# Image patches read in place by the embedding's matmuls of a two-lane vision tower

## The chip, the cores and the metric

The program runs on one core of one Trainium2 chip. The metric is the time of one launch on the device, in microseconds (us). Before the change the median of 3 runs is 5488.51 us (5484.39 to 5494.68).

## The reference, cut to what matters

64 images of 3 x 224 x 224 numbers go through a patch embedding (a convolution of 16 x 16 pixels with a step of 16, 128 channels out), two transformer layers and a retention block (the "tower"). After it come two mixture-of-experts layers with an attention between them. All of it is computed in float32. The change touches only the embedding:

```python
def _patch_embed(images, conv_w, conv_b, cls_token, pos_emb):
    y = conv_general_dilated(images, conv_w, window_strides=(16, 16), padding='VALID', ...)
    patches = (y + conv_b[None, :, None, None]).reshape(B, 128, -1).transpose(0, 2, 1)   # 196 patches an image
    return concatenate([cls, patches], axis=1) + pos_emb
```

## The kernel before, in words

**Work and lanes.** The images are taken in 32 pairs. A pair is 2 x 198 token columns (N = 396; C = 99 is a quarter of it). Two lanes, 0 and 1, each hold one pair and four of the eight PSUM banks. Every engine walks one list of steps, `order`, in which the steps of both lanes are interleaved; a string of digits in `TURNS` says whose step comes next. Each engine does its part of a step in that order and waits on semaphores, so an instruction that waits holds back everything that stands behind it on its engine.

**Bodies.** The tower is a row of bodies of some 235 us with a barrier behind each: one body from `TURNS["first"]`, 14 turns of a loop and one more body from `TURNS["loop"]`, and one from `TURNS["last"]`. In a loop body lane 0 starts a new pair (first half: embedding, norm, first layer) and takes it through the second half, while lane 1 finishes its pair's second half and then starts a new one. So the order of a loop body has `("tail", 0, 0)` and `("embed", 0)` near its start and, past the middle, this stretch (packing steps left out):

```
heads(0,1,8)  tail(1,0)  heads(0,1,9)  embed(1)  norm(1,0,0)  heads(0,1,10)  proj(0,1)  norm(0,3,0)  norm(1,0,1)
```

**Images.** `load_images` (L388) issues 12 transfers of SyncE's queue that bring one pair into the one buffer `img`: 128 partitions hold 16 pixel rows of 3 channels, twice, the second copy moved by 8 pixels. Partition lines hold 2 images x 14 x 224 pixels. The weights `wp` are laid out so that 8 matmuls, one for each px of 0 to 7, sum the whole patch; the pixels that belong to one px lie 16 numbers (64 bytes) apart. Before the change GpSimd copies them together: `pack_piece` (L401) copies 392 numbers of each partition from `img` to `packed`, eight pieces for a pair, as the steps `("pack", L, k)` of the order. `embed` (L579) then multiplies `packed[:, px, :]`, which is contiguous. `packed` and `img` together are a double buffer: the next pair lands in `img` while `packed` is read.

**SyncE's queue in a loop body** (L506 to L536), in this order: the 12 loads for lane 1's next pair; 16 transfers that blank rows for the mixture; a wait until lane 0's eight pieces are packed (`pack_done`); the 12 loads for lane 0's next pair; then for each of the two finished pairs ("tails") a store of `h_row` to `h_rows` (L521) and one of `x1_row` to `x1_rows` (L524), each a transfer of 99 partitions x 512 numbers; then the waits that end the body.

**Tails.** `tail(L, 0)` takes a finished pair's result: TensorE transposes it, ScalarE copies it to the single buffer `h_row`, VectorE takes its statistics, GpSimd their roots. In the second tail of a body ScalarE waits, ahead of that copy, until both stores of the first tail have landed:

```python
def tail(L, part):                      # ScalarE
    lane, t = lanes[L], tail_turn(L)
    if part == 0:
        act.wait_ge(t_mm, t + 1)
        if t:
            act.wait_ge(rows_stored, 32 * t)
        keep(h_row[:, :, :].rearrange("p c d -> p (c d)"), ps[0:C, lane.bank, :], t_row)
```

The names of the rows: `xa` a lane's tokens, `ha` their norm, `shared` a lane's scratch (softmax terms, attention output), `rec` the reciprocals of the softmax sums, `rs` and `two_rs` roots of norms, `ps` PSUM.

Of the kernel before, what the change touches and what calls it, by code (L numbers as in the profile page):

```python
# [17 lines left out]
PATCH = 16  # L18
SIDE = 14
PATCHES = SIDE * SIDE  # L20
# [22 lines left out]
PACKS = PATCH // 2  # L43
# [59 lines left out]
def just_tail(lane):  # L103
# [3 lines left out]

TURNS = {
    "loop": 
        "1100011020100210210101211201001101010110110100101011010101101201010100110100201001012010101000011010"  # L110
        "10101000010101100103131303001011010100101010111101001010301100101111113010101101310103101000",
    "first": 
        "2200202002000000002100200002100100100013031010001010010000100000101000000130300310100010101000001011"
        "01010110003010013100300101010000",
    "last": "111111011111111111111111111111111111111111101110111011111111",
}

# [72 lines left out]
def tower(nc, x, w, out):  # L190
# [13 lines left out]
    with ExitStack() as ctx:  # L204
# [104 lines left out]
        with ExitStack() as phase:  # L309
# [8 lines left out]

            big = {name: sba("w_" + name, list(w[name].shape)) for name in TOWER}
            img = sba("img", [128, 2, SIDE, SIDE * PATCH])  # L320
            packed = sba("packed", [128, PACKS, 2 * PATCHES])
            blank = sba("blank", [128, BLANK_ROWS, ROW])

            def make_lane(k):
# [43 lines left out]
                return lane  # L368

            lanes = (make_lane(0), make_lane(1))  # L370
            img_loaded, pack_done, rows_stored, scattered, blanked = (
                sem(n) for n in ("img_loaded", "pack_done", "rows_stored", "scattered", "blanked"))


            h_row, x1_row = (sba(n, [C, 4, D]) for n in ("h_row", "x1_row"))
# [16 lines left out]
            def blank_rows(engine, turn):  # L392
                for m in range(2):
                    for e in range(EXPERTS):
                        rows = slot_rows[m][bass.ds(turn * BLANK + e * CAP, BLANK), :].rearrange("(a r) d -> a (r d)", r=BLANK_ROWS)
                        engine.dma_start(rows, blank[0:BLANK // BLANK_ROWS, :, :].rearrange("p r d -> p (r d)"))\
                            .then_inc(blanked, 16)

            def pack_piece(pool, px):

                return pool.tensor_copy(packed[:, px, :].rearrange("p (b i j) -> p (b i) j", b=2, i=SIDE),  # L401
                                        img[:, :, :, px::PATCH].rearrange("p b i j -> p (b i) j"))

            with nc.Block(no_gpsimd_drain=True) as block:
                loaded, preset = scattered, rows_stored

                @block.sync
                def _(sp):
                    for name in SMALL:
                        sp.dma_start(small[name][:], w[name]).then_inc(loaded, 16)  # L410
                    for name in TOWER:
                        sp.dma_start(big[name][:], w[name]).then_inc(loaded, 16)
                    sp.wait_ge(preset, 1)
                    load_images(sp, 0)
                    sp.wait_ge(loaded, 16 * (len(SMALL) + len(TOWER)))
                    sp.wait_ge(img_loaded, 192)

                @block.vector
                def _(dve):
                    dve.memset(img[:], 0.0).then_inc(preset, 1)  # L420
                    dve.memset(blank[:], 0.0).then_inc(preset, 1)
                    dve.wait_ge(loaded, 16 * (len(SMALL) + len(TOWER)))
                    dve.wait_ge(preset, 2)
                    dve.tensor_scalar(blank[:, :, D], small["row_no"][:, 0:1].to_broadcast([D, BLANK_ROWS]), 0.0, 1.0 * NOWHERE,
                                      ALU.mult, ALU.add).then_inc(preset, 1)

# [12 lines left out]
                def _(act):  # L439

                    act.wait_ge(preset, 3)
                    blank_rows(act, 0)
                    for m in range(2):
                        act.dma_start(slot_groups[m][GROUPS:, :], blank[:, 0:ROW_GROUP, :].rearrange("p r d -> p (r d)"))\
                            .then_inc(blanked, 16)
                    act.wait_ge(blanked, 16 * (2 * EXPERTS + 2))

                @block.gpsimd
                def _(pool):
                    pool.memset(neg_half[:], -0.5)  # L450
                    pool.memset(pick.before[:, 0, :].bitcast(F32), 0.0)
                    for lane in lanes:
                        pool.memset(lane.mp[:], 0.0)
                        pool.memset(lane.rv2[:], 0.0)
                        pool.memset(lane.vp[:], 1.0)
                    pool.wait_ge(img_loaded, 192)
                    for px in range(PACKS):
                        pack_piece(pool, px)

            clear(nc, sems)  # L460
            nc.all_engine_barrier()  # L461
# [1 line left out]
            def body(turns, plan, tails, pair_next, blank_next=None):  # L463
# [13 lines left out]
                chains = []  # L477
                for L in range(2):
# [4 lines left out]
                    if 0 not in plan[L] and tails[L] is not None:  # L483
                        chain += just_tail(L)
                    chains.append(chain)
                chains += [[("pack", L, k) for k in range(PACKS)] if 0 in plan[L] else [] for L in range(2)]
                order = in_turns(chains, turns)

                order = [step for step in order if step[0] != "pack" or pair_next[1 - step[1]] is not None]

                def norm_io(L, n):

# [13 lines left out]
                with nc.Block(no_gpsimd_drain=True) as block:  # L506

                    @block.sync
                    def _(sp):

                        if pair_next[1] is not None:
                            load_images(sp, pair_next[1])
                        if blank_next is not None:
                            blank_rows(sp, blank_next)
                        if pair_next[0] is not None:
                            sp.wait_ge(pack_done, PACKS)
                            load_images(sp, pair_next[0])
                        for L in range(2):
                            if tails[L] is not None:
                                sp.wait_ge(t_row, tail_turn(L) + 1)  # L520
                                sp.dma_start(h_rows[rows_of(tails[L]), :], h_row[:, :, :].rearrange("p c d -> p (c d)"))\  # L521
                                    .then_inc(rows_stored, 16)
                                sp.wait_ge(t_x1, 4 * (tail_turn(L) + 1))
                                sp.dma_start(x1_rows[rows_of(tails[L]), :], x1_row[:, :, :].rearrange("p c d -> p (c d)"))\  # L524
                                    .then_inc(rows_stored, 16)
                        stored = 32 * sum(t is not None for t in tails)
                        if stored:
                            sp.wait_ge(rows_stored, stored)
                        packed_pairs = sum(0 in plan[1 - k] and pair_next[k] is not None for k in range(2))
                        if packed_pairs:  # L530
                            sp.wait_ge(pack_done, PACKS * packed_pairs)
                        images = 192 * sum(p is not None for p in pair_next)
                        if images:
                            sp.wait_ge(img_loaded, images)
                        if blank_next is not None:
                            sp.wait_ge(blanked, 16 * 2 * EXPERTS)  # L536

                    @block.tensor
                    def _(pe):
# [32 lines left out]
                        def embed(L):  # L572
                            lane = lanes[L]
                            if L == 1:
                                pe.wait_ge(pack_done, PACKS)
                            if plan[L][0] == 1:
                                pe.wait_ge(lane.a_done, 1)
                            for px in range(PACKS):
                                mm = pe.matmul(ps[:, lane.bank + 3, 0:2 * PATCHES], big["wp"][:, px * D:(px + 1) * D],  # L579
                                               packed[:, px, :], start=(px == 0), stop=(px == PACKS - 1))  # L580
                            mm.then_inc(lane.embed_mm, 1)

                        def qkv(L, i, part):
# [483 lines left out]
                    def _(pool):  # L1067
# [10 lines left out]
                                                 lane.rs[:, 0:4 * groups].unsqueeze(2).to_broadcast([C, 4 * groups, D // groups]))\  # L1078
                                    .then_inc(lane.group_spread, 1)

                        def pack(L, k):

                            pool.wait_ge(img_loaded, 192 * (L + 1))
                            pool.wait_ge(lanes[L].embed_mm, 1)
                            pack_piece(pool, k).then_inc(pack_done, 1)

                        def tail(L, part):
                            t = tail_turn(L)
                            if part == 0:
# [7 lines left out]
                                pool.wait_ge(t_xn, 4 * (t + 1))  # L1097
                                pick_scatter(pool, pick, t, 0, xn_row, scattered)

                        walk(order, {"norm": norm, "pack": pack, "tail": tail})  # L1100
                        turns = sum(t is not None for t in tails)
                        if turns:
                            pool.wait_ge(scattered, 128 * turns)
# [876 lines left out]
```

## Time and profile before

| | |
|---|---|
| median of 3 runs | 5488.51 us |
| the profiled execution, its time | 5484.56 us |
| its span in the trace | 5482.8 us |
| mean granted TensorE clock | 0.818 of full speed |
| busy: TensorE matmuls, VectorE, GpSimd, ScalarE | 4464.1, 3132.9, 1862.7, 1596.9 us |

The span is the time from the first to the last instruction. Busy shares are averages over stages with different limits: the tower takes the first 70% of the span, the mixtures and the attention the rest. In a timeline, a row is a run of alike instructions on one engine: start, length, engine, line, operation, out<-in, how many, and in brackets how long the engine had been idle and what ended that.

### The profile page before, as it was taken

The numbers are of one execution on the slowest core, as the hardware profiler recorded it, in microseconds if no ns is written. First come the engines' busy times: TensorE is split into PE (matmuls) and PEld (weight loads), VectorE is DVE, ScalarE is ACT, GpSimd is POOL, SyncE is SP. The second block draws the span as 40 slices with busy tenths as digits, with TensorE's granted clock in tenths as the row PEclk, the third lists the DMA queues.
The fourth block names the chain that finished last, engine by engine and source line by source line (L and its number), as shares of the span: only waits on it lengthen the run. The fifth ranks groups of instructions, "written<-read, shape, count | busy, mean of one in ns | idle before, by whom it ended". The sixth has DMA issues, their size and how long they took to land. (4 is left out here: it accounts for less than half of the span.)

```text
span 5482.8 us, 97563 instructions
## 1 busy us (share of the span) xinstructions
PE 4464.1 (81%) x38160; PEld 2977.7 (54%) x38160; DVE 3132.9 (57%) x8850; ACT 1596.9 (29%) x3262; POOL 1862.7 (34%) x1952
## 2 busy tenths in 40 slices
PE   3797888889888888888888798888599868786991
PEld 2454555545555555555545455554389846664881
DVE  1455555545555554555555555555344399996776
ACT  1232232223223222222323232222155422222440
POOL 1122222222222222222222312221245557777671
PEclk8878787877888877788977877787599988888995
DMA  7133121413312142221314222110055432211666
GB/s 184 16 77 76 27 71 27 91 25 75 76 27 71 27 91 46 56 74 27 75 23 91 67 36 73 27 25 8 12 168 165 144 114 74 66 46 39 192 199 215
DMA packets 248157, 414.79 MB, mean 76 GB/s; under 512 B 39852, under 2 KB 147262, under 8 KB 247678
## 3 DMA queue, kind: packets, MB, share of 16 engines
q1 hardware_dynamic: 193054, 337.64, 25.9%
q0 software_dynamic: 39168, 56.80, 3.3%
q10 hardware_dynamic: 15456, 13.76, 0.7%
q8 instruction: 325, 5.32, 0.4%
q14 instruction: 154, 1.26, 0.1%
HBM read 216.74 MB, written 191.24 MB: 74 GB/s over the span
## 5 line engine op out<-in xcount | busy, mean ns | idle before, releaser
L779 ACT ACTIVATE shared<-ps 99x396 f32<-99x396 f32 (+1 forms) x1472 | 661.8, 500 | 1498.1 <-PE ps L618 859.6
L1073 POOL TENSOR_TENSOR rs<-eps,neg_half 99x4 f32<-99x4 f32 (+1 forms) x224 | 371.4, 1658 | 1864.7 <-DVE eps L876 1863.6
L936 DVE TENSOR_REDUCE mp<-ps 99x4 f32<-99x788 f32 x512 | 468.6, 970 | 125.4 <-PE ps L618 123.9
L1230 POOL DMA_INDIRECT done_rows<-m_o,m_to_row x456 | 440.9, 967 | 288.5 <-DVE m_o L1399 167.4
L1287 PEld LDWEIGHTS ps<-m_wt,m_g 128*128 128x128 f32 x2736 | 370.3, 191 | 46.0 <-DVE m_g L1391 10.8
L1287 PE MATMUL ps<-m_wt,m_g 128*128 128x128 f32 x2736 | 378.8, 275 | 0.7 <-DVE m_g L1391 0.6
L618 PE MATMUL ps<-kst,qst 64*99 64x198 f32 x2048 | 254.9, 367 | 144.7 <-DVE mp L936 96.5
L661 PE MATMUL ps<-shared,vp 99*32 99x198 f32 (+1 forms) x4096 | 347.5, 419 | 17.7 <-ACT shared L779 17.6
L1012 DVE TENSOR_TENSOR shared<-ps,w_decay 99x396 f32<-99x396 f32 (+1 forms) x512 | 211.0, 461 | 254.0 <-PE ps L750 253.5
L305 POOL DMA_INDIRECT slot_rows<-xn_row,slot x256 | 254.9, 996 | 216.7 <-DVE slot L299 146.9
L618 PE MATMUL ps<-qst,kst 64*99 64x198 f32 x2048 | 316.9, 349 | 14.2 <-ACT shared L779 10.1
L618 PEld LDWEIGHTS ps<-qst,kst 64*99 64x99 f32 x2048 | 210.2, 212 | 206.1 <-issue 96.7
L618 PEld LDWEIGHTS ps<-kst,qst 64*99 64x99 f32 x2048 | 175.3, 232 | 255.8 <-DVE mp L936 181.3
L305 POOL DMA_INDIRECT slot_rows<-b_z_row,b_slot x256 | 273.8, 1069 | 90.7 <-issue 83.6
L555 PE MATMUL ps<-w_stat_all,shared 128*99 128x99 f32 x1536 | 198.4, 278 | 123.3 <-issue 80.7
L555 PEld LDWEIGHTS ps<-w_stat_all,shared 128*99 128x99 f32 x1536 | 171.4, 185 | 195.9 <-issue 95.3
L1091 POOL TENSOR_TENSOR two_rs<-two_eps,neg_half 99x8 f32<-99x8 f32 x32 | 52.4, 1637 | 643.8 <-DVE two_eps L1043 643.7
L401 POOL COPY packed<-img 128x392 f32<-128x392 f32 x256 | 210.9, 848 | 150.5 <-DMA img<-x_dram 128.2
L779 ACT ACTIVATE shared<-xa 128x396 f32<-128x396 f32 x160 | 85.3, 533 | 564.6 <-DVE xa L899 189.2
L568 PE MATMUL ps<-w_ident,rs 99*32 99x99 f32 x6144 | 200.7, 283 | 58.6 <-POOL rs L1073 58.2
L579 PE MATMUL ps<-packed,w_wp 128*128 128x392 f32 x512 | 194.3, 536 | 65.2 <-PEq L461 65.2
L750 PE MATMUL ps<-shared 32*99 32x396 f32 (+1 forms) x1024 | 215.6, 605 | 35.1 <-issue 35.1
(271 smaller groups left out, 9081.4 us busy)
## 6 DMA issues: line engine op xcount, KB each, us to landing
slot_rows<-blank SPq DMA_DIRECT2D x240, 412.5 KB
img<-x_dram SPq DMA_DIRECT2D x192, 196.0 KB
img<-x_dram SPq DMA_DIRECT2D x192, 189.0 KB
m_wt<-WM_dram SPq DMA_DIRECT2D x57, 578.0 KB
m_xrow<-slot_rows SPq DMA_DIRECT2D x114, 264.0 KB, 3.9
m_wt<-WM_dram SPq DMA_DIRECT2D x57, 450.0 KB, 3.5
b_back<-done_rows SPq DMA_DIRECT2D x64, 198.0 KB
c_back<-done_rows SPq DMA_DIRECT2D x64, 198.0 KB
```

Of the source, the lines that this page charges most:

```text
L305: pool.indirect_dma_start(slot_rows[m], bass.IndirectOffsetOnAxis(ap=p.slot[:, 2 * c + k:2 * c + k + 1], axis=0), rows[:, c, :], None).the ...
L401: return pool.tensor_copy(packed[:, px, :].rearrange("p (b i j) -> p (b i) j", b=2, i=SIDE), img[:, :, :, px::PATCH].rearrange("p b i j -> ...
L555: mm = pe.matmul(ps[0:C, bank_s, c * width:(c + 1) * width], lane.sq[:, chunk(c)], rhs, start=True, stop=True)
L618: mm = pe.matmul(ps[0:C, lane.bank + bank, t * TP:(t + 1) * TP], left[r, 2 * four + t, left_cols], right[r, 2 * four + t, right_cols], sta ...
L661: mm = pe.matmul(ps[32 * h:32 * h + 32, lane.bank + 2 + four, b * TP:(b + 1) * TP], lane.vp[0:rows, at:at + 32], lane.pt[0:rows, (u - 1) % ...
L750: pe.matmul(ps[0:C, lane.bank + k % 3, 0:2 * width].rearrange("p (h t) -> p h t", h=2), lane.t1[rows, chunk(2 * b + kk)], lane.qeo[rows, : ...
L779: act.activation(dst, src, func, bias=bias, scale=scale).then_inc(done, 1)
L936: dve.tensor_reduce(m, ps[0:C, at:at + 2, 0:2 * TP].rearrange("p n (h t) -> p n h t", h=2)[:, :, :, 0:T], AX.X, ALU.max, negate=True).then ...
L1012: dve.tensor_tensor(lane.rt[:, k % 3, :, 0:width], ps[0:C, lane.bank + k % 3, 0:2 * width].rearrange("p (h t) -> p h t", h=2), decay[:, st ...
L1073: pool.tensor_tensor(lane.rs[:, 0:4 * groups], lane.eps[:, 0:4 * groups], neg_half[:, 0:4 * groups], ALU.pow).then_inc(lane.rsqrt, 1)
L1230: pool.indirect_dma_start(done_rows, bass.IndirectOffsetOnAxis(ap=to_row[:, j, c:c + 1], axis=0), o[:, j % OUT_RING, c, :], None)\
L1287: mm = pe.matmul(ps[:, 6 + j % 2, c * D:(c + 1) * D], g[:, j % 2, n, c * D:(c + 1) * D], wt[:, j % RING, at_down + n * D:at_down + (n + 1) ...
```

## The change

It drops the buffer `packed`, the semaphore `pack_done` and every packing step; the matmuls of `embed` read `img` with a step of 16 numbers. The digits 2 and 3 (packing) are taken out of `TURNS`; the order of all other steps stays as it was. The waits that `pack_done` gave are put on other semaphores.

```diff
 TURNS = {
-    "loop": "1100011020100210210101211201001101..."   (192 steps)
+    "loop": "1100011001001010101110100110101011..."   (176 steps)
...
-            packed = sba("packed", [128, PACKS, 2 * PATCHES])
...
-                    pool.wait_ge(img_loaded, 192)
-                    for px in range(PACKS):
-                        pack_piece(pool, px)
...
                     def _(sp):
                         if pair_next[1] is not None:
+                            if 0 in plan[0]:
+                                sp.wait_ge(lanes[0].embed_mm, 1)
                             load_images(sp, pair_next[1])
                         if blank_next is not None:
                             blank_rows(sp, blank_next)
                         if pair_next[0] is not None:
-                            sp.wait_ge(pack_done, PACKS)
+                            sp.wait_ge(lanes[1].embed_mm, 1)
                             load_images(sp, pair_next[0])
...
-                        if packed_pairs:
-                            sp.wait_ge(pack_done, PACKS * packed_pairs)
...
                         def embed(L):
                             if L == 1:
-                                pe.wait_ge(pack_done, PACKS)
+                                pe.wait_ge(img_loaded, 192)
...
                             for px in range(PACKS):
                                 mm = pe.matmul(ps[:, lane.bank + 3, 0:2 * PATCHES], big["wp"][:, px * D:(px + 1) * D],
-                                               packed[:, px, :], start=(px == 0), stop=(px == PACKS - 1))
+                                               img[:, :, :, px::PATCH].rearrange("p b i j -> p (b i) j"), start=(px == 0), stop=(px == PACKS - 1))
...
-                        def pack(L, k):
-                            pool.wait_ge(img_loaded, 192 * (L + 1))
-                            pool.wait_ge(lanes[L].embed_mm, 1)
-                            pack_piece(pool, k).then_inc(pack_done, 1)
```

## Rows read from the trace of the kernel before

**Rows 1.** The page, part 2: 40 equal slices of the span, busy tenths and granted clock.

```profile
PE   3797888889888888888888798888599868786991
...
PEclk8878787877888877788977877787599988888995
```

**Rows 2.** The page, part 5: the packing and the embedding's matmuls.

```profile
L401 POOL COPY packed<-img 128x392 f32<-128x392 f32 x256 | 210.9, 848 | 150.5 <-DMA img<-x_dram 128.2
...
L579 PE MATMUL ps<-packed,w_wp 128*128 128x392 f32 x512 | 194.3, 536 | 65.2 <-PEq L461 65.2
```

**Rows 3.** Timeline of GpSimd around a loop body's second embedding.

```profile
644.20 3.23 POOL L401 COPY packed<-img 128x392 f32<-128x392 f32 x4 [1.50 <-PE ps L579]
647.48 1.01 POOL L1073 TENSOR_TENSOR rs<-eps,neg_half 99x4 f32<-99x4 f32 x1
```

**Rows 4.** Timeline of SyncE's queue, the same body.

```profile
492.19 9.12 SPq L388 DMA_DIRECT2D img<-x_dram  x12
...
590.00 6.20 SPq L388 DMA_DIRECT2D img<-x_dram  x12
596.40 1.00 SPq L521 DMA_DIRECT2D h_rows<-h_row  x1
597.50 0.64 SPq L524 DMA_DIRECT2D x_rows<-x_row  x1
```

**Rows 5.** DMA issues: transfer, how many, KB each.

```profile
img<-x_dram SPq DMA_DIRECT2D x192, 196.0 KB
img<-x_dram SPq DMA_DIRECT2D x192, 189.0 KB
```

**Rows 6.** Stretches behind that load: us, busy of PE, PEld, DVE, ACT, POOL, PEclk, DMA, GB/s.

```profile
590.00:609.50 19.50, 14.88 (x125) 9.83 (x127) 13.99 (x24) 5.60 (x13) 6.04 (x2) 0.73 1.10 123
609.50:611.50 2.00, 2.00 (x14) 0.59 (x7) 1.21 (x2) 0.00 (x0) 0.00 (x0) 0.50 0.65 186
611.50:613.00 1.50, 1.50 (x7) 0.99 (x7) 0.88 (x3) 0.00 (x0) 0.00 (x0) 0.50 0.08 22
```

**Rows 7.** Timeline of ScalarE, the same body.

```profile
638.26 0.60 ACT L779 ACTIVATE h_row<-ps 99x512 f32<-99x512 f32 x1
644.70 0.53 ACT L779 ACTIVATE shared<-xa 128x396 f32<-128x396 f32 x1 [5.85 <-DVE xa L899]
```

**Rows 8.** Timeline of TensorE, the same body.

```profile
633.20 1.55 PE L679 MATMUL ps<-rec,w_unsum 128*32 128x99 f32 x32
...
638.53 5.53 PE L579 MATMUL ps<-packed,w_wp 128*128 128x392 f32 x16
643.99 0.89 PE L679 MATMUL ps<-rec,w_unsum 128*32 128x99 f32 x32
```

**Rows 9.** Timeline of VectorE, the same body.

```profile
640.90 0.77 DVE L944 RECIPROCAL rec<-ps 128x99 f32<-128x99 f32 x1
```

**Rows 10.** Stretches behind a barrier and behind the embedding, columns as in rows 6.

```profile
494.00:500.00 6.00, 4.37 (x16) 3.42 (x17) 1.32 (x9) 0.60 (x1) 1.01 (x1) 0.51 0.96 122
...
644.00:650.00 6.00, 4.14 (x53) 2.88 (x52) 3.16 (x10) 1.07 (x2) 5.29 (x6) 1.00 0.00 0
```

**Rows 11.** A stretch at the end of the preparation, columns as in rows 6.

```profile
62.00:64.00 2.00, 0.00 (x0) 0.00 (x0) 0.00 (x0) 0.00 (x0) 0.00 (x0) 1.00 0.45 167
```

**Rows 12.** First body: timelines of VectorE, GpSimd and TensorE.

```profile
73.05 0.57 DVE L899 TENSOR_TENSOR xa<-ps,w_pos 128x392 f32<-128x392 f32 x1 [7.66 <-PE ps L579]
75.21 0.16 DVE L876 TENSOR_SCALAR eps<-ps 99x4 f32<-99x4 f32 x1 [1.60 <-PE ps L555]
...
86.56 2.38 POOL L401 COPY packed<-img 128x392 f32<-128x392 f32 x3 [33.98 <-DMA img<-x_dram]
89.00 1.05 POOL L1073 TENSOR_TENSOR rs<-eps,neg_half 99x4 f32<-99x4 f32 x1
...
112.42 6.35 PE L579 MATMUL ps<-packed,w_wp 128*128 128x392 f32 x16
```

**Rows 13.** The instructions that read `packed`: ns of one (least, median, most), starts, form.

```profile
L579 PE MATMUL ps<-packed,w_wp x512: 492/492/1022, 65.2 to 3740.2; 128*128 128x392 f32 x171
```

More of the change, by code:

```diff
@@ L109 @@
     "loop":
-        "1100011020100210210101211201001101010110110100101011010101101201010100110100201001012010101000011010"
-        "10101000010101100103131303001011010100101010111101001010301100101111113010101101310103101000",
+        "1100011001001010101110100110101011011010010101101010110101010100110100010010101010100001101010101000"
+        "0101011001011000101101010010101011110100101001100101111110101011011010101000",
     "first":
-        "2200202002000000002100200002100100100013031010001010010000100000101000000130300310100010101000001011"
-        "01010110003010013100300101010000",
+        "0000000000000100000010010010001010100010100100001000001010000001000101000101010000010110101011000010"
+        "0110000101010000",
     "last": "111111011111111111111111111111111111111111101110111011111111",
@@ L370, in tower @@
             lanes = (make_lane(0), make_lane(1))
-            img_loaded, pack_done, rows_stored, scattered, blanked = (
-                sem(n) for n in ("img_loaded", "pack_done", "rows_stored", "scattered", "blanked"))
+            img_loaded, rows_stored, scattered, blanked = (
+                sem(n) for n in ("img_loaded", "rows_stored", "scattered", "blanked"))
             h_row, x1_row = (sba(n, [C, 4, D]) for n in ("h_row", "x1_row"))
@@ L397, in blank_rows @@
                             .then_inc(blanked, 16)
-            def pack_piece(pool, px):
-                return pool.tensor_copy(packed[:, px, :].rearrange("p (b i j) -> p (b i) j", b=2, i=SIDE),
-                                        img[:, :, :, px::PATCH].rearrange("p b i j -> p (b i) j"))
             with nc.Block(no_gpsimd_drain=True) as block:
@@ L485, in body @@
                     chains.append(chain)
-                chains += [[("pack", L, k) for k in range(PACKS)] if 0 in plan[L] else [] for L in range(2)]
                 order = in_turns(chains, turns)
-                order = [step for step in order if step[0] != "pack" or pair_next[1 - step[1]] is not None]
                 def norm_io(L, n):
@@ L528, in _ @@
                             sp.wait_ge(rows_stored, stored)
-                        packed_pairs = sum(0 in plan[1 - k] and pair_next[k] is not None for k in range(2))
-                        if packed_pairs:
-                            sp.wait_ge(pack_done, PACKS * packed_pairs)
                         images = 192 * sum(p is not None for p in pair_next)
@@ L1098, in tail @@
                                 pick_scatter(pool, pick, t, 0, xn_row, scattered)
-                        walk(order, {"norm": norm, "pack": pack, "tail": tail})
+                        walk(order, {"norm": norm, "tail": tail})
                         turns = sum(t is not None for t in tails)
```

## The prediction

> **What bounds the kernel now.** I read the page first. Its slices [rows 1] show the tower (the first 28 of 40) with TensorE at eight or nine tenths and its clock mostly at 7 to 8 tenths; the change touches nothing behind it. In a body no engine is full for long: two chains share the engines in a fixed order, and what counts is which wait ends last at each step. The groups by cost [rows 2] show what the change works on: 256 packing copies on GpSimd, 848 ns each, 210.9 us in all, and 512 matmul records of the embedding (16 for a pair: each of the 8 matmuls is two). GpSimd is busy a third of the span, so its 210.9 us are worth something only where a piece stands in front of a root or holds back a matmul. Therefore I read timelines of one loop body around the second embedding, by engine, next.
>
> **Packing goes.** The most crowded place is behind `embed(1)`: four pieces run from 644.20 to 647.43, and the root of a norm starts at 647.48 [rows 3]. The root needs a square of ScalarE that starts at 644.70 (below), then matmuls and an operation of VectorE, which fill most of the time up to 647.4, so I take 0; if all four pieces held it, 3.2 us a body. Elsewhere pieces run while GpSimd would be idle. The cover is the wait for VectorE's statistics, which stays. So in the loop the removal itself is worth 0, at most 3.2 x 15 = 48 us.
>
> **Loads move, and stores behind them.** This is the part I think decides. SyncE's queue is served in order: at 590.00 the 12 loads for lane 0's next pair, at 596.40 and 597.50 the two stores of the first tail [rows 4]. Before the change they go when lane 0's eighth piece is packed, here at about 589.9. After it, the same loads wait for `embed_mm` of lane 1, and the two stores, though their data have long been ready, stand behind that wait. Lane 1's chain has `tail(1,0)` ahead of `embed(1)`, and there ScalarE waits for exactly these two stores before it may overwrite `h_row`. Before, they had landed some 26 us earlier; afterwards they can't start until the embedding that comes behind that tail is done.
>
> How long do they take? The 12 loads carry 6 x 196 + 6 x 189 KB, 2.37 MB [rows 5]. From 590.00 to 609.50 the transfers run at 123 GB/s, that is 2.40 MB, the loads and little else. Only then comes a burst at 186 GB/s, and by 611.50 it is quiet but for 22 GB/s [rows 6]. So the stores land behind the loads, 21.5 us after the first load was issued (23.0 at most). [...]
>
> Now the clock of one body. ScalarE copies `h_row` at 638.26, and its next work, a square, is at 644.70 [rows 7]. TensorE runs `embed(1)` from 638.53 to 644.06 and then `unsum` at 643.99 [rows 8], for which VectorE's reciprocal at 640.90 (0.77 us) had long been ready [rows 9]. After the change:
> - the embedding still ends at 644.06 (nothing ahead of it waits for the blocked copy: its input has landed, and `heads(0,1,9)` needs ScalarE's work of the step before the tail);
> - the loads start at about 644.2; the stores have landed at 644.2 + 21.5 = 665.7, and with some 0.5 us for the semaphore ScalarE copies at 666.2 instead of 638.26;
> - VectorE's part of the tail stands ahead of its reciprocal of `heads(0,1,9)`, so it waits too. The reciprocal ends 3.41 us behind the start of the copy, as it does now (641.67 - 638.26), at 669.6. `unsum` starts then instead of 643.99: **25.6 us later**. The embedding used to cover 2.3 us of the 27.9, hence the difference.
> - Both lanes' chains pass here, lane 1 by its square, lane 0 by `unsum`, so nothing else can fill the hole. The hole is one of the end of the body too: nothing later has slack for 25 us.
>
> TensorE is idle in it. Behind the 6 us of a barrier the granted clock is 0.51 for the next 6 us, while it is 1.00 from 644 to 650 now [rows 10]. `unsum` takes 1.55 us at the low level and 0.89 at the high one [rows 8]. The 4.14 us of matmuls of that stretch [rows 10] would double at the lower level if all were on the path; they share it with VectorE, so I take 2.5 us, between 0 and 5.
>
> That is 25.6 + 2.5 = 28.1 us in each of the 14 turns of the loop, 393 us. The body behind the loop has no loads for lane 0 (`pair_next[0]` is None), so its stores go at once: 0. The last body loads nothing.
>
> **Loads for lane 1** now wait for `embed(0)`. Now they start at 492.19 [rows 4], at the start of the body; then they start some 12 us later (an estimate: 5.5 us for the embedding [rows 8] and as much for the barrier's wake and the tail ahead of it), take about 20 us, and the blanks follow. They are needed at `embed(1)`, over 100 us on: 0, and the blanks are waited for only at the end.
>
> **Preparation.** Its eight pieces (8 x 0.85 us) go, but transfers still run at 167 GB/s until shortly before 64 us [rows 11] and the barrier waits for them: 0.
>
> **First body.** Here the removal gains. The first norm of lane 0 has its statistics at 75.37, but its root runs at 89.00, because three pieces stand ahead of it and wait for the second pair's images until 86.56 [rows 12]. Without them the root runs 13.6 us earlier. The second pair's loads then start when `embed(0)` ends, at about 73.0, and land within 21.5 us (the loads of rows 6 with the stores behind them), at 94.5; `embed(1)` would be reached at 112.42 - 13.6 = 98.8 [rows 12], so it doesn't wait. Gain 13.6 us.
>
> **The stepped read.** No matmul of this trace reads with a step, so I bound it. [...] Below: nothing; the step can't make it faster. Above: the only row with this step is GpSimd's copy, 848 ns for 392 numbers [rows 2]; at that rate an embedding takes 8.2 us more. The middle is a read at half the pace, like the embedding's records at the low clock, at most 1022 ns instead of 492 [rows 13]: 5.4 us more. [...]
>
> **Sum.** 5484.6 + 393 - 13.6 = 5864 us on the profiled execution. The median is 4 us above that execution, so I forecast 5868 us, 6.9% slower. With the bounds of the terms (26 to 31 us a body) it is 5825 to 5910.
>
> **Rivals.**
> - **B, the stepped read costs double**: 32 embeddings x 5.4 us, all of them on the path (those of lane 1 lie ahead of the loads that ScalarE waits for; those of lane 0 hold TensorE's next matmul): +172, about 6040 us. For it: nothing shows a free stepped read. [...]
> - **C, the stores slip in beside the loads.** They are issued within 8.1 us of the first load [rows 4]. Then ScalarE goes at some 652.4, `unsum` is 11.9 us late, with the clock 14 us: 14 x 14 - 13.6, about 5670. Against: the burst behind the loads [rows 6].
> - **D, faster: the stores are off the path**, and packing had held roots back. It decides if lane 1's embedding ends over 22 us ahead of ScalarE's copy, say because TensorE runs that far ahead. Then only gains are left: 13.6 us, and up to 48 in the bodies, 5427 to 5475. Against: `embed(1)` is two steps behind `tail(1,0)` in one order for all engines, and TensorE ends it 5.8 us behind the copy now [rows 7, 8].
>
> **Chances.** My case 0.60, B 0.26, C 0.05, D 0.05, the rest (a longer hole, or images late in the first bodies) 0.04. A measurement of this kernel can tell about 0.2% (11 us) from no change. Faster holds D, 0.05; within 0.2% is 0.02, taken from the rest; slower 0.93. My case's own range is 5825 to 5910; the range given reaches to B, 5815 to 6045, and leaves out C and D.
>
> **What would show it.** ScalarE's second `h_row` copy of a loop body some 28 us behind TensorE's transposes, released by the stores; a hole of about 25 us in TensorE's timeline behind `embed(1)` in 14 bodies and none in the fifteenth; the stores about 22 us behind the embedding. The embedding's records at 492 ns for my case, near 820 for B. The first body's root at about 75.4. A loop body of 235 us now would become 263. If bodies are 235 us or less, the step on the stores is wrong, and I'd look at ScalarE's wait first.

## The result and the profile after

| | before | after |
|---|---|---|
| median of 3 runs | 5488.51 us | 6059.51 us (6055.99 to 6073.87) |
| ratio of the runs | | 1.105, 95% interval 1.102 to 1.108 |
| span of the profiled execution | 5482.8 us | 6057.7 us |
| mean granted TensorE clock | 0.818 | 0.792 |

The change costs 571 us, 10.4%. I had forecast 5868 us with a range up to 6045: the direction was right and the time lies outside the range. The hole that I had put into each turn of the loop is there, and rival B, the stepped read at half the pace, came true on top of it.

The page after: the clock's row of [rows 1], the matmuls of [rows 2], and a group of VectorE whose idle time was 57.4 us before:

```profile
PEclk8778786868777777868778777878769988889896
...
L566 PE MATMUL ps<-img,w_wp 128*128 128x392 f32 x512 | 344.1, 839 | 65.2 <-PEq L452 65.2
...
L1019 DVE BATCH_NORM_STATS2 bn<-h_row 99x6 f32<-99x128 f32 x128 | 27.9, 281 | 525.8 <-ACT h_row L766 525.8
```

The embedding's matmuls (L566) last 839 ns in the mean where they lasted 536 [rows 2]. VectorE's first operation of a tail (L1019) has been idle for 525.8 us ahead of its 128 instances, all of it behind ScalarE's copy of `h_row`. Who waited for whom, ScalarE (us in all, times, longest), and the embedding's records as in [rows 13]:

```profile
ACT h_row L766 <- DMA x_rows<-x_row: 470.6, 14, 34.5
...
L566 PE MATMUL ps<-img,w_wp x512: 833/834/1022, 65.2 to 4305.4; 128*128 128x392 f32 x171
```

14 waits of 33.6 us each (470.6 / 14) for the store of `x1_row`: one in each turn of the loop, as forecast. The second turn of the loop, the counterpart of [rows 3, 4, 7, 8, 9], the timelines of SyncE's queue, ScalarE, TensorE, VectorE and GpSimd:

```profile
702.09 6.17 SPq L387 DMA_DIRECT2D img<-x_dram  x12
708.46 1.22 SPq L511 DMA_DIRECT2D h_rows<-h_row  x1
709.78 0.61 SPq L514 DMA_DIRECT2D x_rows<-x_row  x1
...
724.31 0.60 ACT L766 ACTIVATE h_row<-ps 99x512 f32<-99x512 f32 x1 [33.54 <-DMA x_rows<-x_row]
728.24 0.53 ACT L766 ACTIVATE shared<-xa 128x396 f32<-128x396 f32 x1 [3.33 <-DVE xa L886]
...
691.13 10.77 PE L566 MATMUL ps<-img,w_wp 128*128 128x392 f32 x16
727.78 1.55 PE L666 MATMUL ps<-rec,w_unsum 128*32 128x99 f32 x32 [25.88 <-DVE rec L931]
729.26 3.00 PE L675 MATMUL ps<-shared,w_wo 128*128 128x396 f32 x4
...
726.95 0.77 DVE L931 RECIPROCAL rec<-ps 128x99 f32<-128x99 f32 x1
...
733.51 1.01 POOL L1060 TENSOR_TENSOR rs<-eps,neg_half 99x4 f32<-99x4 f32 x1 [4.75 <-DVE eps L863]
```

The embedding takes 10.77 us instead of 5.53. The loads start 0.2 us behind its end (701.90), the stores 6.4 and 7.7 us after them, and ScalarE's copy, ready at 690.77 (724.31 less its 33.54 us of waiting), runs at 724.31. TensorE stands still for 25.88 us behind the embedding, until VectorE's reciprocal.

Stretches behind the load, columns as in rows 6, and behind the hole, the counterpart of [rows 10]:

```profile
702.00:721.50 19.50, 0.00 (x0) 0.00 (x0) 0.00 (x0) 0.00 (x0) 0.00 (x0) 0.59 1.09 122
721.50:723.50 2.00, 0.00 (x0) 0.00 (x0) 0.00 (x0) 0.00 (x0) 0.00 (x0) 0.50 0.63 186
723.50:725.00 1.50, 0.00 (x0) 0.00 (x0) 0.06 (x1) 0.60 (x1) 0.00 (x0) 0.50 0.02 8
725.00:731.00 6.00, 3.22 (x35) 2.29 (x36) 3.60 (x16) 0.53 (x1) 1.64 (x1) 0.50 0.10 34
```

122 GB/s for 19.5 us, the burst at 186 GB/s behind it, then quiet: the figures of [rows 6] again, with every engine at 0 until ScalarE's copy. Then the clock is 0.50 from 725 to 731, and `unsum` takes 1.55 us.

First body, the counterpart of [rows 12], GpSimd and TensorE:

```profile
79.18 1.04 POOL L1060 TENSOR_TENSOR rs<-eps,neg_half 99x4 f32<-99x4 f32 x1 [73.66 <-DVE eps L863]
...
65.21 10.85 PE L566 MATMUL ps<-img,w_wp 128*128 128x392 f32 x16 [65.21 <-PEq L452]
...
102.61 10.76 PE L566 MATMUL ps<-img,w_wp 128*128 128x392 f32 x16
...
118.00:125.00 7.00, 7.00 (x87) 3.99 (x84) 0.78 (x1) 4.45 (x10) 0.00 (x0) 0.50 0.99 230
```

The root runs 9.8 us earlier than 89.00, and `embed(1)` starts 9.8 us earlier than 112.42.

**Where the 571 us are.** I mark the bodies by the starts of ScalarE's copy of `h_row`. A turn has two of them, so the first and the 29th are those of the first tails in the first turn and in the body behind the loop, and the 14 turns lie between. In the profiled executions the 14 turns take 3333.5 us before and 3882.5 after: 549 us more, 39.2 a turn. What is ahead of the first turn grows by 5.0 us (259.9 to 264.9), and what is behind the last by 20.9.

### The profile page after: what moved, and what is told of

Same layout as the page of the kernel before. It is cut to its first block and busy times, and to the rows that moved or that the text cites. A ratio compares the mean times of both kernels' runs of the same rounds, so it can differ in the third digit from the quotient of the medians.

```text
span 6057.7 us, 97045 instructions
## 1 busy us (share of the span) xinstructions
PE 4700.0 (78%) x38160; PEld 3043.0 (50%) x38160; DVE 3133.6 (52%) x8850; ACT 1595.9 (26%) x3262; POOL 1657.4 (27%) x1696
## 5 line engine op out<-in xcount | busy, mean ns | idle before, releaser
L666 PE MATMUL ps<-rec,w_unsum 128*32 128x99 f32 x4096 | 143.7, 294 | 370.1 <-DVE rec L931 366.2
L566 PE MATMUL ps<-img,w_wp 128*128 128x392 f32 x512 | 344.1, 839 | 65.2 <-PEq L452 65.2
L666 PEld LDWEIGHTS ps<-rec,w_unsum 128*32 128x32 f32 x4096 | 117.3, 132 | 422.0 <-DVE rec L931 408.0
L1019 DVE BATCH_NORM_STATS2 bn<-h_row 99x6 f32<-99x128 f32 x128 | 27.9, 281 | 525.8 <-ACT h_row L766 525.8
## 6 DMA issues: line engine op xcount, KB each, us to landing
m_xrow<-slot_rows SPq DMA_DIRECT2D x114, 264.0 KB, 3.7
```

What stands on the lines that cost most here:

```text
L666: mm = pe.matmul(ps[32 * q:32 * q + 32, lane.bank + 2 + four, chunk(c)], big["unsum"][:, c * D + 32 * q:c * D + 32 * q + 32], lane.rec[:, ...
```

## Experiments

The same marks for each kernel, from its profiled execution, beside the median of its runs. The kernel before was run again beside each of the three groups of runs; its median there is given too. These medians lie between 5479.6 and 5500.7 us, so a difference between kernels of different groups carries some 20 us of that. The marks are those of one execution each.

| kernel | median us | before beside it | first mark | 14 turns |
|---|---|---|---|---|
| before | 5488.5 | | 259.9 | 3333.5 |
| after | 6059.5 | | 264.9 | 3882.5 |
| stores first | 5623.6 | 5500.7 | 264.0 | 3455.7 |
| adjacent numbers | 5859.0 | 5500.7 | 254.8 | 3715.6 |
| both | 5445.0 | 5500.7 | 246.8 | 3312.3 |
| before, loads late | 5874.8 | 5500.7 | 268.3 | 3698.6 |
| stores between | 5790.3 | 5479.6 | 259.1 | 3630.7 |
| pieces later in the first body | 5474.9 | 5479.6 | 251.8 | 3323.4 |
| copies for nobody | 5498.0 | 5482.6 | 246.6 | 3346.1 |
| pieces twice | 5519.2 | 5482.6 | 266.6 | 3356.9 |

**1. The stores ahead of the wait.**

```diff
+                        if 0 in plan[1]:
+                            store_tail(0)          # the two waits and stores of the first tail, as they were
                         if pair_next[0] is not None:
                             sp.wait_ge(lanes[1].embed_mm, 1)
                             load_images(sp, pair_next[0])
-                        for L in range(2):
-                            ...
+                        if 0 not in plan[1]:
+                            store_tail(0)
+                        store_tail(1)
```

> The changed kernel with the first tail's two stores put ahead of the wait for embed(1) and of the 12 loads on SyncE's queue. Theory S (stores behind the loads hold ScalarE; the stepped read costs a double apart from that): the hole behind embed(1) goes, 14 x (25.6 + 2.2) = 389 us less than the changed kernel, about 5670 us; ScalarE's copy of h_row waits for no DMA; the embedding's records stay at 834 ns. Rival L (the lost double buffer: images are loaded too late): the loads start where they did, so the time stays near 6058 us.

5623.6 us, ratio to before 1.024 (1.018 to 1.031): 436 us less than the changed kernel. The list of what ended the idle time ahead of the instructions on `h_row` has no transfer any more (first line); the rest is on the embedding and on SyncE's waits:

```profile
  PE ps L752: 98.8, 20
...
PEld ps L571 <- issue: 260.8, 454, 65.8
...
SPq L528 <- DMA img<-x_dram: 172.6, 14, 12.7
SPq L494 <- PEq L494: 1083.3, 17, 121.4
...
L571 PE MATMUL ps<-img,w_wp x512: 833/834/1023, 65.8 to 3875.2; 128*128 128x392 f32 x171
```

The loads start as late as in the changed kernel, behind `embed(1)`, so rival L falls. No idle time ahead of the embedding's weight loads or matmuls (L571) is put down to a transfer ("issue" is time in which the engine waited for nothing that the profile shows). SyncE does wait 12.3 us for the images at the end of each turn (L528), but then longer at the barrier for the other engines (L494), so the late loads are off the path here. The stores' place is worth 436 us, 31 us a turn, where 389 were expected.

**2. 14 adjacent numbers.**

```diff
-                                               img[:, :, :, px::PATCH].rearrange("p b i j -> p (b i) j"), ...
+                                               img[:, :, :, px * SIDE:(px + 1) * SIDE].rearrange("p b i j -> p (b i) j"), ...
```

> The changed kernel with its embedding reading 14 adjacent numbers of each image row instead of every sixteenth (its result is not the embedding of the patches); all waits stay. Theory S: the records return to 492 ns, an embedding to 5.5 us, 32 x 5.4 = 172 us less, about 5885 us; the hole of 25 us in each of 14 bodies stays, 27.9 us less some 0 for the copy's shift. Rival P (the long records come from loads into the same buffer or from the many short runs of 14, not from the step): records stay near 834 ns and the time near 6058 us.

5859.0 us: 200 us less than the changed kernel, where 172 were expected. The instructions that read `img` and the waits of `h_row` (us, times):

```profile
L566 PE MATMUL ps<-img,w_wp x512: 491/492/1022, 66.5 to 4116.8; 128*128 128x392 f32 x171
...
  DMA x_rows<-x_row: 400.4, 14
```

The records are at 492 ns, in the same buffer and with runs of 14, so it is the step that lengthens them. The hole stays: 28.6 us of waiting a turn instead of 33.6, the 5 us less being the shorter embedding. This kernel is my forecast's case, the hole without the price of the step: 5868 was forecast. That it comes within 9 us is partly luck: by experiment 3 the hole is 414 us instead of 393, and the removal of the packing gives 56 instead of 13.6.

**3. Both edits.**

> The two edits together: stores first, and 14 adjacent numbers instead of every sixteenth. Theory S: both costs go and nothing else is left but the removal of the packing: 6058 - 389 - 172 = 5497 us, or 5470 if the first body's 13.6 us are gained as worked out. If packing on GpSimd had held roots back in the bodies (rival D), up to 48 us less: 5425 us.

5445.0 us, ratio to before 0.992 (0.989 to 0.994). So the four kernels make a square: the step costs 179 us without the hole and 200 with it, the hole 414 without the step and 436 with it, and the removal of the packing, with the loads moved, gives back 56 us (33 to 61 by the interval). The sum, -56 + 179 + 436 = 559, is the changed kernel's 6059.5 less the 5500.7 of before beside these runs; against its own runs of before it is 571. Of the first body's 13.6 us, 13.1 are there in this execution (first mark 246.8 instead of 259.9). But the kernel of experiment 2 runs the same instructions up to that mark and reaches it at 254.8, 5.1 us earlier than before. The rest is taken up in experiments 8 to 10.

**4. The kernel before with late loads.**

```diff
                             sp.wait_ge(pack_done, PACKS)
+                            sp.wait_ge(lanes[1].embed_mm, 1)
                             load_images(sp, pair_next[0])
```

> The kernel before, with its packing and contiguous reads, and one more wait on SyncE's queue: the loads of lane 0's next pair wait for lane 1's embed_mm as well. Theory S: the stores are held as in the changed kernel, 14 x 27.8 = 389 us more than before, about 5875 us. Rival (the hole needs the missing double buffer or the longer embedding): near 5488 us, since the images still land over 60 us before they are packed.

5874.8 us, ratio 1.071 (1.065 to 1.078). One wait added to a kernel that still packs and reads contiguous numbers makes the whole hole. Expected were 5875. Some of that closeness is luck: in the profiled execution 8.4 us are ahead of the first mark, where nothing was expected, and the turns give 365 of the 389 us. What ScalarE's copy of `h_row` waited for:

```profile
  DMA x_rows<-x_row: 396.2, 14
```

**5. The stores between the wait and the loads.**

```diff
                         if pair_next[0] is not None:
                             sp.wait_ge(lanes[1].embed_mm, 1)
+                        if 0 in plan[1]:
+                            store_tail(0)
+                        if pair_next[0] is not None:
                             load_images(sp, pair_next[0])
```

> The changed kernel with the first tail's two stores behind the wait for embed(1) but ahead of the 12 loads. Theory S: the wait stays and only the place behind the loads goes: the stores are issued at once and land some 4 to 5 us behind the embedding instead of 22, so 17 us less in each of 14 bodies, 240 us less than the changed kernel, about 5820 us. Rival (the wait for the embedding is what costs, the loads ahead are harmless): near 6058 us. Rival (only the loads matter): near 5624 us, as with the stores first.

5790.3 us, 269 us less than the changed kernel and 167 more than with the stores first. It splits the hole's 436 us: 167 for the wait on the embedding, 269 for the place behind 2.37 MB of loads (240 were expected). Both rivals fall. SyncE's queue and ScalarE's copy in one turn:

```profile
672.95 0.29 SPq L508 DMA_DIRECT2D h_rows<-h_row  x1
673.34 0.30 SPq L511 DMA_DIRECT2D x_rows<-x_row  x1
...
677.33 0.60 ACT L772 ACTIVATE h_row<-ps 99x512 f32<-99x512 f32 x1 [15.68 <-DMA x_rows<-x_row]
```

The second store lands within 3.7 us of its end of issue (673.64), and ScalarE has waited 15.68 us instead of 33.54.

**6. Eight steps in one kernel.**

```diff
+                            def taken(step):
+                                return img[:, :, :, 0:(SIDE - 1) * step + 1:step].rearrange("p b i j -> p (b i) j")
+                            pe.matmul(bank, wp[:, 0*D:1*D], taken(1), start=True, stop=False)
+                            pe.matmul(bank, wp[:, 1*D:2*D], taken(2), start=False, stop=False)
...
+                            mm = pe.matmul(bank, wp[:, 7*D:8*D], taken(16), start=False, stop=True)
```

The lines left out are alike, with steps 3, 4, 5, 8 and 12.

> The stores-first kernel with each of the embedding's 8 matmuls reading img at another step: 1, 2, 3, 4, 5, 8, 12 and 16 numbers of 4 bytes (its result is not the embedding). [...] Rival G (the cost grows with the distance): 492 ns rising step by step to 834 ns at 16. Rival A (any step costs): 834 ns from step 2 on.

One execution: 5587.3 us. One embedding at the high clock (1.00 from 646 to 657), two records a row (the lines stand for steps 1, 2, 3, 4, 5, 8, 12 and 16):

```profile
646.88 0.93 PE L574 MATMUL ps<-img,w_wp 128*128 128x392 f32 x2
647.65 0.87 PE L575 MATMUL ps<-img,w_wp 128*128 128x392 f32 x2
648.36 1.12 PE L576 MATMUL ps<-img,w_wp 128*128 128x392 f32 x2
649.31 1.55 PE L577 MATMUL ps<-img,w_wp 128*128 128x392 f32 x2
650.69 1.50 PE L578 MATMUL ps<-img,w_wp 128*128 128x392 f32 x2
652.01 1.58 PE L579 MATMUL ps<-img,w_wp 128*128 128x392 f32 x2
653.41 1.55 PE L580 MATMUL ps<-img,w_wp 128*128 128x392 f32 x2
654.79 1.50 PE L581 MATMUL ps<-img,w_wp 128*128 128x392 f32 x2
```

From one start to the next, for both records, medians at the high clock: 0.71 us at step 2, 0.95 at 3, 1.38 at 4, 1.32 at 5, 1.40 at 8, 1.37 at 12; two contiguous records of the kernel before take 0.66. So a step of 2 costs 0.05 us a pair, a step of 3 about 0.3, and the price is there in full at step 4, where the numbers lie 16 bytes apart, and doesn't grow with the distance (1.32 to 1.40 us a pair from there to step 12). G and A fall. Only numbers of 4 bytes were tried, so the runs don't tell 16 bytes from four numbers.

**7. The shortened format.**

```diff
+                            def short(step):
+                                return lane.qst[:, :, :].rearrange("p t n -> p (t n)")[:, 0:(2 * PATCHES - 1) * step + 1:step]
+                            pe.matmul(bank, place[:, 0, :], short(1), start=True, stop=False)
+                            pe.matmul(bank, place[:, 1, :], short(2), start=False, stop=False)
+                            pe.matmul(bank, place[:, 2, :], short(4), start=False, stop=False)
...
+                            pe.matmul(bank, wp[:, 5*D:6*D], taken(16), start=False, stop=False)
...
```

> As the kernel of steps, but five of the 8 matmuls multiply in the shortened format (fp32r, one record a matmul instead of two) and read a buffer of that format at steps 1, 2, 4, 1 and 4; the others read img in float32 at steps 1, 16, 1 (its result is not the embedding). [...]

One execution: 5462.9 us. Weight loads (PEld) and matmuls of one embedding (the matmuls are those at steps 2, 4, 1 and, last, 4):

```profile
621.27 0.33 PEld L583 LDWEIGHTS ps<-qst,place_rows 128*128 128x128 f32 x1
621.63 0.31 PEld L584 LDWEIGHTS ps<-qst,place_rows 128*128 128x128 f32 x1
...
621.27 0.54 PE L582 MATMUL ps<-qst,place_rows 128*128 128x392 f32 x1
621.63 0.54 PE L583 MATMUL ps<-qst,place_rows 128*128 128x392 f32 x1
621.99 0.36 PE L584 MATMUL ps<-qst,place_rows 128*128 128x392 f32 x1
...
624.52 0.81 PE L588 MATMUL ps<-qst,place_rows 128*128 128x392 f32 x1
```

The starts at steps 2 and 4 are both 0.36 us apart, and the weight loads between them last 0.31 to 0.33 us, so the weight loads may set the pace there and these rows don't settle what a step costs. At step 4 the shortened matmul of 392 numbers at 621.63 took no more than 0.36 us to the start of the next (621.99), about half of the 0.69 us of a float32 record at that step; yet the last of the embedding, at step 4 too, lasted 0.81 us. What a step of 4 costs in this format is open.

**8. The pieces of the first body behind its first root.**

```diff
     "first":
-        "2200202002000000002100200002100100100013...",
+        "0000000000000222222221000000100100100013...",
```

> The kernel before with one string changed: in the first body the eight pieces of lane 0 stand directly ahead of embed(1), so none stands ahead of the first norm's root. Theory: the root runs at 75.4 us instead of 89.0 and the first body is 13 us shorter, as in the run with both edits (first copy of h_row at 246.8 us instead of 259.9): 13 us less than before, a ratio of 0.9976. If the pieces then hold up embed(1) (images land at about 86.5, eight pieces take 6.8 us, embed(1) is reached at 98.8), the gain is smaller.

5474.9 us against 5479.6, ratio 0.999 (0.997 to 1.001). The root does run early, and all eight pieces then run in a row behind the images:

```profile
74.18 1.05 POOL L1072 TENSOR_TENSOR rs<-eps,neg_half 99x4 f32<-99x4 f32 x1 [22.05 <-DVE eps L875]
85.36 6.32 POOL L400 COPY packed<-img 128x392 f32<-128x392 f32 x8 [10.13 <-DMA img<-x_dram]
```

The first mark moves by 8.1 us in the profiled execution instead of 13, but as a time it can't be told from no change, nor from the 13 us expected. The kernel before spreads over 52 us in its 17 runs beside this one (5457 to 5509), the kernel with both edits over 13 us (5441 to 5454 in 10). The lengths of the turns suggest why: the stretch from ScalarE's second copy of a body to the next body's first takes 94 to 96 us or about 100, and little in between (90.7 for the last). In the profiled execution of before, 6 of the 14 take 99 us or more; with both edits, 2. The kernel before, stretches of such a turn of the long kind (second copy at 638.26), and of a short one (403.34), at the same distance from the copy:

```profile
418.00:424.00 6.00, 6.00 (x25) 3.63 (x25) 5.46 (x28) 2.21 (x5) 0.75 (x4) 1.00 0.00 0
...
653.00:659.00 6.00, 6.00 (x50) 4.32 (x42) 3.60 (x24) 0.41 (x2) 0.71 (x4) 0.50 0.01 3
```

Both turns have the same 724 matmuls between the two copies and run alike for 13 us. Then the granted clock is 1.00 in the one and 0.50 in the other: the matmuls with `w_wg` (L701) start 15.3 us behind the copy in the short one and 17.5 in the long one.

**9. Copies on GpSimd that nobody needs**, in the kernel with both edits, at the places of the old ones.

```diff
+                        def pack(L, k):
+                            pool.tensor_copy(packed[:, k, 0:384].rearrange("p (r j) -> p r j", r=6),
+                                             big["wp"][:, ::PATCH].unsqueeze(1).to_broadcast([128, 6, 64]))
```

> The kernel with both edits (stores first, 14 adjacent numbers) and GpSimd's 16 copies of a loop body put back at their old places in the order, from a constant table at a step of 16 into a buffer that nobody reads, with no wait and no semaphore (the result is not the embedding of the patches). Theory W (the work of the pieces holds something back on GpSimd or wakes the clock's falls): a loop turn grows from 236.6 to about 238 us, the time by 20 to 30 us, to about 5470 us. Rival F (the pieces' time is free and what the kernel before paid beyond its first body came from their waits): the time stays at 5445 us.

5498.0 us against 5482.6, ratio 1.003 (1.001 to 1.005), where the kernel with both edits had 0.992. So these copies are not free, and F falls. Theory W has the right sign; against the 5445.0 of another group the 53 us are twice what it gave, and the profiled executions differ by 41. The turns are 34 us longer in all (3346.1 against 3312.3), 25 of them in their first halves (143.1 against 141.3 us on average). VectorE's `x_row` of the tails, here and with both edits:

```profile
L1046 DVE TENSOR_SCALAR x_row<-h_row,mv,two_rs x128: 332/341/843, 257.9 to 3950.6; 99x128 f32<-99x128 f32 x128
...
L1042 DVE TENSOR_SCALAR x_row<-h_row,mv,two_rs x128: 336/341/347, 258.1 to 3912.1; 99x128 f32<-99x128 f32 x128
```

30 of the 128 last over 400 ns, and the 128 take 15 us more in all. In the kernel before none lasts over 347 ns, as no copy runs beside any of them, and its first halves take the same 141.3 us as with both edits: its pieces wait for images and for the embedding, and stand beside other work. So this run shows that such copies can cost, not what the pieces cost in the kernel before.

**10. Pieces twice.**

```diff
                             pool.wait_ge(lanes[L].embed_mm, 1)
+                            pool.tensor_copy(extra[:, k, :].rearrange("p (b i j) -> p (b i) j", b=2, i=SIDE),
+                                             img[:, :, :, k::PATCH].rearrange("p b i j -> p (b i) j"))
                             pack_piece(pool, k).then_inc(pack_done, 1)
```

> The kernel before with each piece copied twice, the first time into a buffer that nobody reads. Theory F (the pieces lie beside other work): the 8 pieces more of the first body cost it 2.5 us (three stand ahead of the root), the turns nothing or up to the 3.2 us that four more pieces ahead of the root at embed(1) take: between 5485 and 5533 us. The root there is reached 9.22 us behind the copy of h_row now; if the four pieces end exactly when its statistics are ready, as I read it, it moves by their whole 3.2 us, so I expect 5530 us; if it had slack, 5485 us.

5519.2 us against 5482.6, ratio 1.008 (1.005 to 1.010). GpSimd around the second embedding of a turn whose copy of `h_row` starts at 654.65; three copies and VectorE's `place` in the first turn; and `place` in the whole run (ns of one: least, median, most):

```profile
666.90 2.08 POOL L1074 TENSOR_TENSOR rs<-eps,neg_half 99x4 f32<-99x4 f32 x2
...
288.41 0.84 POOL L402 COPY packed<-img 128x392 f32<-128x392 f32 x1
289.20 0.82 POOL L1086 COPY extra<-img 128x392 f32<-128x392 f32 x1
289.97 0.82 POOL L402 COPY packed<-img 128x392 f32<-128x392 f32 x1
...
288.56 2.32 DVE L292 TENSOR_TENSOR place<-hot,rank 99x64 f32<-99x64 f32 x1
...
L292 DVE TENSOR_TENSOR place<-hot,rank x32: 224/226/2316, 288.6 to 3988.7; 99x64 f32<-99x64 f32 x32
```

The root starts 12.25 us behind the copy; before, 9.22. It moved by 3.0 of the 3.2 us added, so the four pieces of [rows 3] had no slack. That they held nothing up either is shown by the kernel with both edits, where no piece is left. Its root, in the turn whose copy starts at 628.30, waits for VectorE's statistics and starts 9.22 us behind the copy too:

```profile
637.52 1.01 POOL L1065 TENSOR_TENSOR rs<-eps,neg_half 99x4 f32<-99x4 f32 x1 [4.76 <-DVE eps L868]
```

The whole costs 37 us, a little less than 14 x 3.0.

## Why the prediction was right or wrong

- **Packing in the bodies, 0.** The place I had read holds: with both edits the root stands at the same distance behind the copy (9.22 us), and doubling the pieces moves it. Yet the kernel before is 56 us slower than the one with both edits. Of its 30.6 us in the profiled executions, 13.1 are ahead of the first mark and 21.2 in the 14 turns, with 3.8 the other way behind the loop. Those 21.2 are all in the second halves of the turns (96.8 against 95.3 us on average), where the kernel before has 6 turns of the long kind and the other 2. Why there are more of them with the packing stays open. I had taken the term as 0, with 48 us as its bound.
- **The stores behind the wait and the loads.** Right in who waits (14 times, none in the body behind the loop), in the landing (ScalarE copies 22.2 us behind the first load, 724.31 - 702.09, where I had 21.5 and 0.5; the 0.5 was an estimate that no row of before shows by itself) and in the 25 us of idle TensorE. From the copy's readiness to `unsum` it is 37.0 us (727.78 - 690.77), 31.3 more than before; 25.6 + 5.4 for the longer embedding is 31.0. I had taken 28.1 us a turn. The kernel before with late loads gives 26.1 by its marks ((3698.6 - 3333.5) / 14) and 26.7 by its median ((5874.8 - 5500.7) / 14); the square gives 29.6 without the step and 31.1 with it by the medians (414 and 436 us over 14), 28.8 and 30.5 by the marks. My 28.1 lies within these.
- **The clock behind the hole, 2.5 us.** 0.50 from 725 to 731; `unsum` lost 0.66 us (1.55 against 0.89) and `proj` behind it 1.3 (3.00 against 1.69). In size as taken.
- **First body, -13.6 us.** Right in what held the root: without the pieces it runs at 74.7 with both edits and at 74.2 in experiment 8, where I had 75.4. At the end of the body less is left: 13.1 us with both edits, 5.1 in experiment 2, 8.1 in experiment 8. In the changed kernel the longer embeddings and the clock hide it.
- **The stepped read, 0. This step failed.** No run shows the 0 that the forecast holds for it. The records went from 492 to 834 ns, and from one start to the next from 329 to 658 ns at the high clock, 0.84 to 1.68 ns a number. Experiment 2 shows that the step alone does it (back to 492 ns with adjacent numbers), and experiment 6 that the price is partly there at step 3 (0.95 us a pair against 0.66) and a doubling from step 4 on (1.32 to 1.40), and no more than that at any distance tried. In time it is 179 to 200 us of the 571. Rival B had the size, 5.4 us an embedding (16 records at half the pace; by [rows 8, 13] they start (5.53 - 0.49) / 15 = 0.336 us apart) against 10.77 - 5.53 = 5.2, and I gave it 0.26. The fault was in the zero: no row showed a stepped read by TensorE at any pace. The one row that had this step, GpSimd's copy (848 ns for 392 numbers, [rows 2]), was slower still.
- **The sum with B, about 6040, and the range's end, 6045.** 6059.5 is 15 to 20 us more. In the turns the sum comes to 28.1 + 2 x 5.4 = 38.9 a turn against 39.2 measured, but by the marks its terms are -1.5 for the packing, 10.2 for the embeddings and 30.5 for the hole, so misses cancel there, which is luck. The excess is in the first body (+5.0 where -13.6 + 10.8 = -2.8 was due) and behind the loop (+20.9 where 10.8 was due for two embeddings). In the first body it goes with the clock, which is 0.50 from 118 to 125 where before it was 1.00; but kernels alike up to the first mark differ there by 8 us (254.8 and 246.8), or by 6 (264.9 and 259.1), so single executions don't settle it. What is behind the loop is open. The range ended 5 us above rival B's sum, though its terms were known to some 2 us a turn only, so it was too narrow at that end. Its own low end was off too: 26 us a turn gives 5839, not 5825. And I had taken 0.2% as what can be told from no change, while the medians of the kernel before alone differ by 21 us, 0.4%.
- Rivals C and D fell. Of D, a gain from the packing's removal exists, 56 us, but the stores decide the sign.

## What to carry to other kernels

Where a wait is moved on a queue, list what stands behind it and who waits for that: on SyncE's queue here two small stores (198 KB each), whose data had long been ready, let ScalarE copy 22.2 us behind the first load when they stood behind the loads, and the second landed within 3.7 us of the end of its issue when they stood ahead of them. They cost more than twice what the longer matmuls did (436 us against 179 to 200), and putting them ahead of the wait takes the 436 us back. The moving operand of these float32 matmuls could be read at a step of two numbers at little cost (355 ns from record to record against 329), and took twice as long from a step of four on (658 to 702 ns). Here the copies that pack on GpSimd cost less (56 us with all that goes with them) than the step (179 us), so they were worth keeping: with the stores first the changed kernel is still 2.4% slower than before.

## What the runs showed of the hardware that I had not expected

- The price of a stepped read is there at the high clock alone. From the start of one record to the next it is 329 ns before and 658 after at the high level (1.00), and 654 and 659 at the low one (0.50; medians of the profiled executions). In the first body, where the first records run slowly in either kernel (653 to 786 ns from start to start before, 656 to 801 after, for the first six), the whole embedding takes 3.1 us more (10.85 against 7.79) instead of 5.2.
- Two operations of VectorE lasted longer beside GpSimd's copies. In experiment 10 `place`, with a median of 226 ns, lasted 2.32 us once, from within the first of three copies in a row until 0.1 us behind the last; before it was 770 ns at most, with both edits 226. The kernel before had a copy beside one of its 32 `place`, that of 770 ns, and beside none of its 128 `x_row`; with the pieces doubled 28 of the `x_row` had one and took 855 to 1049 ns, the others at most 347. Whether the copies are held too, the runs don't show clearly.
- The granted clock took one of two courses in turns with the same work (1.00 in one and 0.50 in the other at the same distance from the copy, experiment 8), and a long turn took about 5 us more: 6 of 14 in the kernel before, 2 with both edits. With the pieces doubled all but the last of these stretches took 97.4 to 98.5 us, so there are more courses than two. What decides is open.
